# A decoder block on eight cores: the last stage in another order, and four small transposes per late group made one

**Profiler page.** One profiled execution on the slowest core, in us unless ns is written; L12 is line 12 of the kernel. 1 busy time (PEld: TensorE's weight loads), 2 busy tenths in 40 slices (PEclk: granted clock), 3 DMA queues, 4 the chain that ended last, 5 costly groups with the idle time before them and its releaser, 6 DMA issues.

```text
span 117.0 us, 3635 instructions; the slowest of 8 cores (114.2 to 117.0 us)
## 1 busy us (share of the span) xinstructions
PE 104.1 (89%) x1400; PEld 79.9 (68%) x1400; DVE 74.0 (63%) x233; ACT 61.7 (53%) x138; POOL 38.0 (32%) x77
## 2 busy tenths in 40 slices
PE   5999978698999999999999979999978583999991
PEld 4777767467767766667665668668857373798991
DVE  5852644756969899988978214473477286263961
ACT  0517735455637868699747668936523227222420
POOL 6960171241582927532320853000023920000000
PEclk9999999999999999999999999999999997559999
DMA  1715532675249860766410000000000000000000
GB/s 58 159 41 117 155 86 78 81 201 158 92 130 245 292 180 35 195 172 179 137 48 6 0 6 0 6 0 6 3 3 0 0 0 0 6 0 0 0 0 22
DMA packets 5828, 8.46 MB, mean 72 GB/s; under 512 B 1183, under 2 KB 3727, under 8 KB 5807
## 3 DMA queue, kind: packets, MB, share of 16 engines
q0 software_dynamic: 1360, 4.48, 13.4%
q1 hardware_dynamic: 4002, 3.41, 11.1%
q10 hardware_dynamic: 450, 0.35, 1.5%
HBM read 7.58 MB, written 0.66 MB: 70 GB/s over the span
## 4 chain that ended last, share of the span: by engine, by line
PE 76%; DVE 9%; issue 6%; POOL 4%; ACT 3%; POOLq 0%; DVEq 0%
PE bank L1346 8%; PE bank L1175 7%; PE bank L986 7%; PE bank L1157 6%; PE bank L1338 5%; PE bank L1246 5%; PE bank L1134 4%; PE bank L1262 3%; PE bank L1048 3%; PE bank L1224 3%; PE bank L1098 3%; PE bank L1080 2%; PE bank L1137 2%; PE bank L1147 2%; PE bank L1056 2%
## 5 line engine op out<-in xcount | busy, mean ns | idle before, releaser
L815 DVE TENSOR_REDUCE nmax<-bank 128x1 f32<-128x384 f32 (+1 forms) x32 | 19.2, 618 | 2.6 <-PE bank L1139 2.5
L655 ACT ACTIVATE prob<-bank 128x512 f32<-128x512 f32 x28 | 16.4, 596 | 4.1 <-PE bank L1157 3.8
L800 DVE TENSOR_REDUCE nmax<-bank 128x4 f32<-128x1024 f32 (+1 forms) x8 | 7.3, 953 | 8.0 <-PE bank L1056 8.0
L550 POOL TENSOR_TENSOR rstd<-veps,neghalf 128x2 f32<-128x2 f32 (+1 forms) x8 | 5.5, 690 | 20.2 <-DVE veps L759 20.1
L693 ACT ACTIVATE prob<-bank 77x512 f32<-77x512 f32 x16 | 8.7, 593 | 3.4 <-PE bank L1250 3.4
L1157 PE MATMUL bank<-Qs,Ks 77*128 77x128 bf16 x112 | 10.5, 220 | 0.0
L545 POOL TENSOR_SCALAR_AFFINE_SELECT prob<-prob 128x512 f32<-128x512 f32 x8 | 5.1, 641 | 16.1 <-ACT prob L655 16.1
L1346 PE MATMUL bank<-mw_sb,hidden 128*128 128x128 f32 x64 | 9.9, 313 | 0.0
L1338 PE MATMUL bank<-xownT,mw_sb 128*128 128x128 f32 x64 | 9.3, 299 | 0.4 <-issue 0.4
L739 ACT ACTIVATE hidden<-bank 128x512 f32<-128x512 f32 x8 | 4.7, 595 | 9.3 <-PE bank L1338 9.3
L1338 PEld LDWEIGHTS bank<-xownT,mw_sb 128*128 128x128 f32 x64 | 8.5, 211 | 1.2 <-issue 1.2
(11 more groups left out here) (169 smaller groups left out, 229.5 us busy)
## 6 DMA issues: line engine op xcount, KB each, us to landing
mw_sb<-in_mw POOLq DMA_DIRECT2D x8, 512.0 KB, 5.1
Ks<-k_scr SPq DMA_DIRECT2D x8, 144.0 KB
Qs<-q_scr SPq DMA_DIRECT2D x4, 144.0 KB
late_sb<-in_late SPq DMA_DIRECT2D x1, 390.0 KB, 4.9
k_scr<-kparts SPq DMA_DIRECT2D x6, 64.0 KB, 2.1
x_sb<-in_x SPq DMA_DIRECT2D x2, 128.0 KB, 3.2
before_sb<-in_before POOLq DMA_DIRECT2D x1, 256.0 KB, 5.1
q_scr<-qparts SPq DMA_DIRECT2D x3, 64.0 KB, 3.1
```

The costliest lines, as they stand in the source:

```text
L655: act.activation(prob[n % PRB][:, i * S:(i + 1) * S], ps[k][:], ACT.Exp).then_inc(s_exp, 1)
L800: ins = dve.tensor_reduce(nmax0[n % 2][:, lt], four[:, :, cols], AX.X, ALU.max, negate=True)
L815: dve.tensor_reduce(nmax[n - NG][:, i:i + 1], ps[k][:, 0:key_blocks(n) * P], AX.X, ALU.max, negate=True)\
```

**Old kernel.**

- median of 3 executions: 118.39 us (118.31 to 120.72)
- the profiled execution: 118.7 us
- its span, core 0, the slowest: 117.0 us
- spans of the cores: 114.2 to 117.0 us
- mean granted TensorE clock of core 0: 0.971
- PE busy: 104.1 us (89%)
- DVE busy: 74.0 us (63%)
- ACT busy: 61.7 us (53%)
- chain that ended last: PE 76%, DVE 9%, issue 6%, POOL 4%, ACT 3%

**Computes.**

```python
# x: (2, 512, 128), ctx: (2, 77, 96), 16 heads of 8 channels
x = x + self_attention(layernorm(x))         # causal, scores - slope * (key - query), softmax
x = x + cross_attention(layernorm(x), ctx)   # biased q, k, v, softmax, then relu(out @ W1 + b1) @ W2 + b2
n = layernorm(x)
p = softmax(n @ gate_w)                      # 8 experts
top_p, top_idx = top_k(p per expert, 128)    # each expert takes 128 of the 512 tokens
y = gelu(n[top_idx] @ w1) @ w2 * top_p       # 128 -> 512 -> 128
x = x + scatter_add(y, top_idx)
```

**Change tried.** The negated maximum of a late group was turned by four transposes, each giving 2 rows (the two parts) for one head. Now one transpose gives 8 rows (two parts times four heads), and ACT's copy writes these 8 rows to each of the four heads' columns of Qs. Ks gets 8 rows for them, a mask that holds ones in the two rows of its own head; the mask is made by DVE in the start and sent by one DMA, in place of two DMAs of constant rows. The scores' matmuls contract over 83 rows where they had 77.

In the last stage PE's fixed program becomes steps of ORDER. The own tokens of the last block go ahead of its gate. The gate's exponentials are taken block by block, each as soon as its logits are there, and the first block's probabilities come ahead of the third block's logits. The second layer of expert 0 comes before the transpose of the probabilities, and the second layer of expert 1 before the first spread.

```diff
-TOP = 2
+TOP = 2 * G
...
-ls 0, fx, ls 1, p1 0, lx 0, p1 1, wqs, xt 0 0, fill 7 7, lx 1, xc 0 0, xt 1 1, kz1 2, xc 1 1, qproj 0 3, kz 0 2,
+ls 0, fx, ls 1, p1 0, lx 0, p1 1, wqs, xt 0 0, fill 7 7, lx 1, hr, xc 0 0, xt 1 1, kz1 2, xc 1 1, qproj 0 3, kz 0 2,
...
-gg 0 7, ms 2 6, x3t 1 5, ow 0 4, x3c 1 5, gg 1 5, gz 0 7, p3 2, ow 1 4, gz 1 5, mx_ 2,
-gp 0, x3t 2 5, x3c 2 5, gg 2 5, ow 2 4, xoc 4, gz 2 5, gx 0, gx 1, gp 1, gx 2, gp 2
+gg 0 7, ms 2 6, x3t 1 5, ow 0 4, x3c 1 5, gg 1 5, gz 0 7, p3 2, gx 0, ow 1 4, mx_ 2,
+gz 1 5, gx 1, x3t 2 5, ow 2 4, gp 0, x3c 2 5, gg 2 5, xoc 4, gz 2 5, gx 2, gp 1, gp 2,
+eh 0, eh 1, eh 2, eo 0, pt, eo 1, rs 0, eh 3, eo 2, eh 4, rs 1, eo 3, eh 5, eo 4, eh 6, eo 5, eh 7, eo 6, eo 7
...
                 for b in range(HALVES):
-                    for at, row, n in ((SLOPES, 0, PARTS), (0, MAXROW - SLOT_ROWS, TOP)):
-                        sp.dma_start(Ks[at:at + n, b], k_fixed[row:row + n, :, columns(half_tiles(b))])\
-                            .then_inc(s_kfixed, 16)
+                    sp.dma_start(Ks[SLOPES:SLOPES + PARTS, b], k_fixed[0:PARTS, :, columns(half_tiles(b))])\
+                        .then_inc(s_kfixed, 16)
...
+            def head_rows():
+
+                sp.wait_ge(s_headrow, 1)
+                sp.dma_start(Ks[0:TOP].rearrange("p b (g j) s -> p (b g) (j s)", j=G),
+                             headrow[:].rearrange("p j s -> p (j s)").unsqueeze(1).to_broadcast([TOP, HALVES * NG, G * W]))\
+                    .then_inc(s_kfixed, 16)
...
                 act.copy(Qs[0:TOP, G * h:G * h + G, lt * P:(lt + 1) * P],
-                         ps[k].bitcast(BF16)[0:TOP, 0:S].rearrange("p (h s) -> p h s", s=P)).then_inc(s_nmT, 1)
+                         ps[k].bitcast(BF16)[0:TOP, 0:P].unsqueeze(1).to_broadcast([TOP, G, P])).then_inc(s_nmT, 1)
...
+            def head_row():
+
+                link(dve.tensor_reduce(pairmask[:], ident[0:TOP, 0:TOP].rearrange("p (r j) -> p j r", j=G), AX.X, ALU.add))
+                dve.tensor_copy(headrow[:], pairmask[:].unsqueeze(2).to_broadcast([TOP, G, W])).then_inc(s_headrow, 1)
...
                 to = take(k, s_nmT, g + 1)[:].bitcast(BF16)
-                for h in range(G):
-                    ins = pe.transpose(to[0:TOP, h * P:(h + 1) * P], nmp[g][:, :, h], identb[:])
-                ins.then_inc(s_nmTp, 1)
+                pe.transpose(to[0:TOP, 0:P], nmp[g][:].rearrange("p r h -> p (r h)"), identb[:]).then_inc(s_nmTp, 1)
...
-            pe.wait_ge(s_moew, 16 * WEIGHT_PIECES)
-            pe.wait_ge(s_xownT, 1)
-            for e in range(HIDDEN):
-                expert_hidden(e)
-            pe.wait_ge(s_prparts, len(G_BLOCKS))
-            prT_to = take(prT_bank, s_prT, 1)[:].bitcast(BF16)
-            for t in range(NT):
-                ins = pe.transpose(prT_to[:, t * P:(t + 1) * P], prparts[:, t].rearrange("p i w -> p (i w)"), identb[:])
-            ins.then_inc(s_prTp, 1)
-            for e in range(E):
-                expert_out(e)
-                if e == 0:
-                    pe.wait_ge(s_prT, 1)
-                    pe.wait_ge(s_rankpicks, 16 * NG)
-                    rank_spread(0)
-                if e == 2:
-                    rank_spread(1)
-                if e + HIDDEN < E:
-                    expert_hidden(e + HIDDEN)
+            def turn_probs():
+                pe.wait_ge(s_prparts, len(G_BLOCKS))
+                prT_to = take(prT_bank, s_prT, 1)[:].bitcast(BF16)
+                for t in range(NT):
+                    ins = pe.transpose(prT_to[:, t * P:(t + 1) * P], prparts[:, t].rearrange("p i w -> p (i w)"), identb[:])
+                ins.then_inc(s_prTp, 1)
```

More of the change, by code:

```diff
@@ L209, in decoder_block @@
         bias2_sb = sb("bias2_sb", [P, 2])
+        pairmask = sb("pairmask", [TOP, G])
+        headrow = sb("headrow", [TOP, G, W], BF16)
         wq_heads = sb("wq_heads", [P, C])
@@ L289, in decoder_block @@
         s_headmask = sem("s_headmask")
+        s_headrow = sem("s_headrow")
         s_wq = sem("s_wq")
@@ L422, in fixed_rows_in @@
             def fixed_rows_in():
-                for at, row, n in ((SLOPES, 0, PARTS), (0, MAXROW - SLOT_ROWS, TOP)):
+                for at, row, n in ((SLOPES, 0, PARTS), (0, PARTS, TOP)):
                     sp.dma_start(Qs[at:at + n], q_fixed[row:row + n]).then_inc(s_qfixed, 16)
                 for b in range(HALVES):
-                    for at, row, n in ((SLOPES, 0, PARTS), (0, MAXROW - SLOT_ROWS, TOP)):
-                        sp.dma_start(Ks[at:at + n, b], k_fixed[row:row + n, :, columns(half_tiles(b))])\
-                            .then_inc(s_kfixed, 16)
+                    sp.dma_start(Ks[SLOPES:SLOPES + PARTS, b], k_fixed[0:PARTS, :, columns(half_tiles(b))])\
+                        .then_inc(s_kfixed, 16)
                 sp.dma_start(bias2_sb[:], late[:, 6 * C + 2:6 * C + 4].rearrange("(d h) o -> h d o", d=HD))\
@@ L464, in rank_picks @@
                     sp.dma_start(picks_sb[VW * i:VW * i + PARTS * E], picks[:, i:E:NG]).then_inc(s_rankpicks, 16)
-            play({"pk": rank_picks, "fx": fixed_rows_in, "kwrite": write_k, "qwrite": write_q, "kread": read_k, "qread": read_q})
+            play({"pk": rank_picks, "fx": fixed_rows_in, "hr": head_rows, "kwrite": write_k, "qwrite": write_q, "kread": read_k, "qread": read_q})
             sp.wait_ge(s_result, E)
@@ L936, in probs @@
                 dve.tensor_tensor(parts[2], strips(rest), parts[1], ALU.subtract).then_inc(s_prparts, 1)
-            play({"ls": first_statistics, "lx": first_norm, "sx": second_norm, "mx_": third_norm, "wqs": scale_queries, "kz": first_keys, "mr0": first_maxima, "np0": first_negmax, "mr_": maxima, "nmp": negmax, "on": output, "sum": add_residual,
+            play({"ls": first_statistics, "lx": first_norm, "sx": second_norm, "mx_": third_norm, "wqs": scale_queries, "hr": head_row, "kz": first_keys, "mr0": first_maxima, "np0": first_negmax, "mr_": maxima, "nmp": negmax, "on": output, "sum": add_residual,
                   "cmr": cross_maxima, "cnp": cross_negmax, "con": cross_output, "mr1": hidden_mlp, "ms": add_mlp, "gz": gate,
@@ L1125, in max_scores @@
                     pe.wait_ge(s_qfixed, 32)
-                    pe.wait_ge(s_kfixed, 64)
+                    pe.wait_ge(s_kfixed, 48)
                     pe.wait_ge(s_qstack[n % NG], 16)
@@ L1319, in gate @@
                 ins.then_inc(s_gate, 1)
[L1321 to L1325, removed]
             def rank_spread(n):
+                if n == 0:
+                    pe.wait_ge(s_prT, 1)
+                    pe.wait_ge(s_rankpicks, 16 * NG)
                 for i, k in enumerate(rank_banks):
@@ L1335, in expert_hidden @@
             def expert_hidden(e):
+                if e == 0:
+                    pe.wait_ge(s_moew, 16 * WEIGHT_PIECES)
+                    pe.wait_ge(s_xownT, 1)
                 bank = take(hid_banks[e % HIDDEN], s_gelu, e + 1)
@@ L1348, in expert_out @@
                 ins.then_inc(s_y, 1)
-            pe.wait_ge(s_moew, 16 * WEIGHT_PIECES)
-            pe.wait_ge(s_xownT, 1)
-            for e in range(HIDDEN):
-                expert_hidden(e)
-            pe.wait_ge(s_prparts, len(G_BLOCKS))
-            prT_to = take(prT_bank, s_prT, 1)[:].bitcast(BF16)
-            for t in range(NT):
-                ins = pe.transpose(prT_to[:, t * P:(t + 1) * P], prparts[:, t].rearrange("p i w -> p (i w)"), identb[:])
-            ins.then_inc(s_prTp, 1)
-            for e in range(E):
-                expert_out(e)
-                if e == 0:
-                    pe.wait_ge(s_prT, 1)
-                    pe.wait_ge(s_rankpicks, 16 * NG)
-                    rank_spread(0)
-                if e == 2:
-                    rank_spread(1)
-                if e + HIDDEN < E:
-                    expert_hidden(e + HIDDEN)
+            def turn_probs():
[4 more added lines that the diff above has]
+                ins.then_inc(s_prTp, 1)
+            play({"mx0": first_max, "nt0": first_negmax, "sc0": first_scores, "pv0": first_values, "xt": turn_xn, "kz1": first_keys, "kproj": part_keys, "krest": key_rest, "qproj": queries, "qrest": query_rest, "vproj": values_in, "ctx": context,
+                  "max": max_scores, "nmt": negmax, "sc": scores, "pv": values, "ot": output, "ont": turn_on,
+                  "res": residual, "x2t": turn_xn2, "q2": cross_queries, "cmx": cross_max, "cnt": cross_negmax,
+                  "csc": cross_scores, "cv": cross_values, "cot": cross_output, "mt": turn_con, "mh": hidden_mlp,
+                  "my": mlp, "x3t": turn_xn3, "ow": own_xn, "gg": gate, "fill": fill,
+                  "eh": expert_hidden, "eo": expert_out, "pt": turn_probs, "rs": rank_spread})
 def bf16_parts(v):
```

**Outcome.** The kernel now needs 1.5% less time.

The kernel after takes 116.66 us (median of 6 executions, 116.04 to 118.04), the kernel before beside it 118.35 us (median of 6). The ratio is 0.985, with a 95% interval of 0.980 to 0.990: faster by 1.5%, about 1.8 us, clear of the noise and within 2%. The range (113.3 to 116.5) missed it by 0.2 us; the forecast gain was 3.3 us. In every comparison the executions in which one die was disturbed are left out of the ratio and of the means of core spans, with the counts that go with them.

A forecast was written before the change was run, and what follows sets the result against it. TensorE was taken to bound the kernel where the change acts; 118.4 us less 1.1 for the transposes and 2.2 for the last stage gave 115.1 us, with a range of 113.3 to 116.5.

The forecast's parts named there:

- Four transposes cost 0.057 us each beyond the first, 1.1 of 1.4 us will be seen: Late groups in the middle: 24 transposes of negated maxima fall away, 1.4 us; 1.1 counted, as groups sometimes await ACT and DVE.
- The mask's copy and its DMA cost nothing: Start of the kernel: the mask's copy on DVE and its DMA fall into slack, counted as nothing.
- The hidden layers start 0.6 us earlier: Last stage: the experts' hidden layers start some 0.6 us earlier, as the own tokens no longer wait behind the gate.
- Expert 0's second layer starts 2.2 us earlier than the transposes of the probabilities did: Last stage: second layer starts about 96.2 us, where the probabilities' transposes began at 98.44; 2.2 us gained.
- Nothing is added on PE later: Rest of the last stage: PE gets no added time after the earlier second layer, so the 2.2 us gain stays whole.
- The sum for one core comes off the time: Whole kernel: the gains of 1.1 and 2.2 us come off the time, 118.4 to 115.1 us.
- The half clock follows the wait; a shorter wait may spare it: Core 0, clock 0.51 from 99 to 105 us after the wait: if spared, up to 3 us more go there.
- The half clock stays twice as long in the denser last stage and eats 3 us: Last stage, strongest way to the other side: the longer half clock eats 3 us, giving 118.1 us.

**Why the prediction was wrong in size.**

The direction was right, the gain of 3.3 us was not: 1.8 us were measured. The main cause of the measured outcome is the last stage. Putting expert 0's second layer ahead of the transpose of the probabilities turned a wait of PE of 2.39 us into one of 0.33 us; with that stage changed alone the ratio was 0.986, with the transposes of the negated maxima changed alone 0.994. The product is 0.980, the lower end of the interval of both together (0.980 to 0.990); the kernel before, against which both were measured, has some 0.4 us more time outside its cores' spans than the changed kernels, and the product counts that twice.

- "Four transposes cost 0.057 us each beyond the first, 1.1 of 1.4 us will be seen": the mechanism was right, the term a little large. From the first to the last exponent score the late groups took 28.7 us where they took 29.5, so 0.8 us. Seven of the eight groups' transposes fall into that stretch, 1.2 us by 0.057 each; where the other 0.4 us went was not traced. With the transposes alone the time fell by 0.7 us, but the slowest core's span fell by 0.2 us only, so that this agreement is luck. The page "TensorE: Matmul & The Clock Gate" of the Trainium skill (section "Wait — 56ns, not 53.3ns?") puts a further 128-column matmul at full clock at 55.6 ns; the trace's 57 agrees.
- "The mask's copy and its DMA cost nothing": not shown either way. In the profiles of before, of the last stage alone and of before filled (24 cores, no mask) the late groups began at 35.4 us in the mean; in the five profiles with the mask (40 cores) at 35.7, with some 0.8 us of scatter from core to core. The scatter is there with and without the mask: on core 1 of both kernels PE waits for the DMA of Qs just before (1.05 us before, 1.33 after), on the cores that begin first it does not. A loss of 0.3 us is possible and was not isolated.
- "The hidden layers start 0.6 us earlier": 0.5. From the first own-token matmul to the first hidden matmul it was 3.7 us and became 3.1 to 3.2.
- "Expert 0's second layer starts 2.2 us earlier than the transposes of the probabilities did": it starts earlier still. The transposes began 5.3 us behind the first hidden matmul and the second layer now begins 3.3 us behind it, 2.0 us less, and with the earlier start of the stage it is 2.6. This step was too careful.
- "Nothing is added on PE later": this is the step that failed. The prediction took the rest of the stage as PE's work alone. From the start of those transposes to PE's last matmul it took 13.1 us before; from the start of expert 0's second layer to the last matmul, the same work, it took 14.0 after, 0.9 us more. With the 2.4 us wait gone, DVE's eight rank counts, one each 0.67 us, which had been off the path, set when PE could use the rank banks, the four PSUM banks they read: PE came back for them with the second write of the probabilities and with the output of expert 4 while DVE still read. Moving the outputs of experts 4, 5 and 7 to other rank banks and the second write of the probabilities behind expert 3's second layer brought the stage, from the first hidden matmul to the last merge, from 17.3 to 16.7 us (18.4 before the change), so 0.6 of the 0.9 us are these waits; the other 0.3 was not traced. Of the forecast 2.2 us for the last stage 1.6 were seen (0.5 from the earlier start and 1.1 in the stage). With the rank banks out of the way it is 2.2 (0.5 and 1.7); that this is the forecast number is luck, as the start of the second layer was put 0.4 us too late and the added time at nothing.
- "The sum for one core comes off the time": it does not quite. The parts sum to 2.4 us (0.8 from the groups, 0.5 and 1.1 from the last stage), and the mean core gained 2.1 (115.2 to 113.2, from the unrounded means); the later start of the groups, 0.3 us in the mean of the profiles, would close the gap. The slowest core's span, in the mean of the executions, gained 1.6 us (116.55 to 114.99).
- "The half clock follows the wait; a shorter wait may spare it": true of the one core that it was read from, and not of most. There the clock fell at 98.1 us, 2 us into the wait of 2.39 us. On eight of the ten fallen cores in the profiles with the old last stage it fell ahead of that wait, between 91.4 and 95.7 us. On the slowest core of the kernel after it fell at 92.4 us, ahead of the hidden layers, with the long wait gone. Filled with matmuls on idle data from some 85 us on, both kernels held a mean clock of 1.00 in 63 of 64 cases (8 cores in 8 executions). With the rank banks moved as well it was 28 of 32; the two falls of that kernel in its profile began at 33.3 and 34.7 us, ahead of the fills. Fewer cores fell after (29 of 56 against 98 of 120), but each paid more, 1.3 us in place of 0.3 for a short fall, as the wait that could take a fall up is gone. For the mean core the two cancel: filling shortened its span by some 0.5 us before and after. The page "TensorE: Matmul & The Clock Gate" of the Trainium skill (section "What's actually happening") says that the clock gate lets half of the pulses through by default and that "activity releases the throttle"; by that rule the idle pieces ahead of the experts bring the fall, and the filled kernels agree, with 1.00 where 0.50 had been granted.
- "The half clock stays twice as long in the denser last stage and eats 3 us": a long fall did cost a core of the kernel after 3.0 us (115.4 against 112.4), but only 4 of 56 cores had one, and the gain shrank without vanishing.

Without the falls of the clock the slowest core gains 1.9 us (115.4 to 113.6, both kernels filled) where the mean core gains 2.1; how late a core's groups start is then what sets it apart from the others. How much each of late starts and clock takes of the measured time was not separated further.

One thing stays open: the time of the kernel before stood 1.7 to 2.6 us above the slowest core's span, 2.1 in the mean, while that of the kernel after stood 1.7 above it in every execution. So some 0.4 of the measured 1.8 us lies outside the spans. No trace here shows why.

**What to carry to other kernels.**

When a wait of one engine is removed, list what the other engines did under its cover: here eight DVE operations of 0.67 us held the banks that the faster PE came back for, and 0.6 us of the 2.6 that the earlier start had gained went there. Where outputs share banks with something a slower engine still reads, give the earliest output the bank that is read first. A kernel whose time is that of the slowest of eight cores wants the spans of all its cores compared beside the time: here the time gained 1.8 us, the slowest span 1.6 and the mean span 2.1.

**What the runs showed of the hardware.**

The granted clock fell to half without one long wait: on core 2 after, PE had been busy for 6.67 of the 8 us from 84 to 92, and the fall came at 92.4, within a wait of 0.9 us that ended at 92.7. Most falls in the traces came in two lengths, near 3.4 us (core 5 before, 95.7 to 99.1) and near 6.9 us (core 2 after, 92.4 to 99.3). Matmuls of 256 bf16 columns (0.11 us each in a row) in those waits, 24 in the kernel after and 43 in the kernel before, cost nothing that can be seen (the last stage stayed at 17.3 and 18.4 us) and brought the executions of the kernel before within 0.13 us of one another.
